# Stacked query and key parts of the narrow attentions: four transfers a head, and six buffers in the banded one

**Profiler page.** One profiled execution on the slowest core, in us unless ns is written; L12 is line 12 of the kernel. 1 busy time (PEld: TensorE's weight loads), 2 busy tenths in 40 slices (PEclk: granted clock), 3 DMA queues, 4 the chain that ended last, 5 costly groups with the idle time before them and its releaser, 6 DMA issues. The chain is left out here.

```text
span 2369.2 us, 41314 instructions
## 1 busy us (share of the span) xinstructions
PE 1997.0 (84%) x11476; PEld 976.8 (41%) x11495; DVE 1461.6 (62%) x3201; ACT 1101.4 (46%) x2109; POOL 577.2 (24%) x625
## 2 busy tenths in 40 slices
PE   3697499999999999996697599997795588898795
PEld 3354222332232332323454545545563355555553
DVE  5666588888888888853666754434444555553543
ACT  2233327777676777775234323333334244345233
POOL 1454100000000000000554256661474000000375
PEclk7799559999999999997799799997997688877998
DMA  7012100000000000000012000004012201000013
GB/s 244 24 36 64 74 11 11 12 21 12 12 12 20 14 12 11 11 1 19 24 36 64 1 1 1 1 1 143 25 45 55 84 35 38 31 32 19 14 45 83
DMA packets 64115, 82.71 MB, mean 35 GB/s; under 512 B 10307, under 2 KB 49859, under 8 KB 63427
## 3 DMA queue, kind: packets, MB, share of 16 engines
q1 hardware_dynamic: 51842, 59.02, 7.5%
q0 software_dynamic: 9984, 20.47, 3.2%
q10 hardware_dynamic: 2112, 1.05, 0.1%
HBM read 58.28 MB, written 21.76 MB: 34 GB/s over the span
## 5 line engine op out<-in xcount | busy, mean ns | idle before, releaser
L1356 DVE TENSOR_REDUCE full_part_max<-ps 128x1 f32<-128x512 f32 x1024 | 635.1, 682 | 101.3 <-PE ps L1249 100.0
L1342 ACT ACTIVATE full_p<-ps 128x512 f32<-128x512 f32 x1024 | 538.8, 601 | 268.7 <-PE ps L1262 266.7
L1249 PE MATMUL ps<-full_ks,full_qs 72*128 72x512 bf16 x1024 | 403.8, 402 | 22.8 <-DMA full_ks<-ones_bf 22.8
L1262 PE MATMUL ps<-full_qs,full_ks 75*128 75x512 bf16 x1024 | 385.5, 387 | 9.4 <-issue 5.0
L1275 PE MATMUL ps<-full_p,full_vh 128*32 128x512 f32 x2048 | 277.1, 613 | 0.8 <-ACT full_p L1342 0.7
L1262 PEld LDWEIGHTS ps<-full_qs,full_ks 75*128 75x128 bf16 x1024 | 97.8, 98 | 315.6 <-ACT full_p L1342 236.3
L1342 ACT ACTIVATE window_p<-ps 128x384 f32<-128x384 f32 (+1 forms) x256 | 117.7, 480 | 176.7 <-PE ps L1240 173.5
L1356 DVE TENSOR_REDUCE window_top<-ps 128x1 f32<-128x384 f32 (+1 forms) x256 | 133.7, 538 | 81.4 <-PE ps L1240 80.7
L1249 PEld LDWEIGHTS ps<-full_ks,full_qs 72*128 72x128 bf16 x1024 | 101.0, 99 | 186.1 <-DVE full_part_max L1356 91.0
L1220 POOL COPY full_vh<-xn 128x128 f32 (+1 forms) x16 | 4.6, 296 | 678.9 <-PE ps L1275 678.8
L1747 POOL TENSOR_TENSOR wide_total<-wide_total,wide_p 128x512 f32<-128x512 f32 x112 | 143.2, 1278 | 71.1 <-ACT wide_p L1845 64.7
(11 more groups left out here) (542 smaller groups left out, 3283.5 us busy)
## 6 DMA issues: line engine op xcount, KB each, us to landing
full_qs<-parts_scratch SPq DMA_DIRECT2D x48, 96.0 KB
full_ks<-parts_scratch SPq DMA_DIRECT2D x48, 96.0 KB
window_qs<-parts_scratch SPq DMA_DIRECT2D x48, 96.0 KB
window_ks<-parts_scratch SPq DMA_DIRECT2D x48, 96.0 KB
L_w<-in_L_ffn_W SPq DMA_DIRECT2D x2, 2048.0 KB, 12.9
L_b<-in_L_ffn_b SPq DMA_DIRECT2D x2, 2048.0 KB, 12.0
parts_scratch<-full_in_parts SPq DMA_DIRECT2D x6, 512.0 KB, 3.6
xn_scratch<-xn SPq DMA_DIRECT2D x12, 256.0 KB, 2.3
```

The lines of the kernel that those rows point to most:

```text
L1249: last = nc.tensor.matmul(bank, qs[t.s][0:ROWS, qt * P:(qt + 1) * P], ks[t.s][0:ROWS, keys], start=True, stop=not head.MASKED)
L1262: last = nc.tensor.matmul(bank, ks[t.s][:, kt * P:(kt + 1) * P], qs[t.s][:, queries], start=True, stop=not head.MASKED)
L1342: nc.scalar.activation(p[:, ring, p_cols], exp_bank(t, v)[:, 0:queries.stop - queries.start], ACT.Exp, scale=w.scale).then_inc(exp_ready, 1)
L1356: nc.vector.tensor_reduce(to[:, u:u + 1], max_bank(t, u)[:, 0:keys.stop - keys.start], AX.X, ALU.max).then_inc(max_taken, 1)
```

**Starting point.**

- median of 3 runs: 2375.46 us (2365.17 to 2376.2)
- profiled execution, its own time: 2371.02 us
- its span in the trace: 2369.2 us
- granted TensorE clock, mean of the span: 0.891
- PE busy: 1997.0 us, 84%
- DVE busy: 1461.6 us, 62%
- ACT busy: 1101.4 us, 46%
- full attention, first matmul on stacks to last scores: 285.8 to 1087.1 us
- banded attention, the same: 1867.9 to 2156.3 us

**Computes.**

```python
def _L0_attn_b_ref(x, W_qkv, b_qkv, W_out, b_out):      # the full attention, x: 2048 tokens of 128
    qkv = x @ W_qkv + b_qkv                              # H = 16 heads of d = 8
    q, k, v = jnp.split(qkv, 3, axis=2)
    ...
    energy = jnp.einsum('bqhe,bkhe->bqhk', q, k)
    attn = jax.nn.softmax(energy, axis=-1) / sqrt(E)
    out = jnp.einsum('bihv,bvhd->bihd', attn, v)
    ...
    return out @ W_out + b_out

def _window_attention(x, w_in, b_in, w_out, b_out):      # the banded attention, WINDOW = 128
    ...
    scores = jnp.einsum('bhqd,bhkd->bhqk', q, k) * scale
    allowed = jnp.abs(diff) <= WINDOW
    scores = jnp.where(allowed[None, None, :, :], scores, NEG)
    attn = jax.nn.softmax(scores, axis=-1)
    ctx = jnp.einsum('bhqk,bhkd->bhqd', attn, v)
    ...
    return x + out

x = x + _L0_attn_a_ref(_layernorm(x, axis=-1))           # causal mean
x = x + _L0_ffn_ref(_layernorm(x, axis=-1), ...)         # mixture of 8 experts, top 2
x = x + _L0_attn_b_ref(_layernorm(x, axis=-1), ...)      # full, narrow heads
x = x + _L0_ffn_ref(_layernorm(x, axis=-1), ...)
x = x + _L1_attn_a_ref(_layernorm(x, axis=-1), ...)      # 2 wide heads
x = x + _L1_ffn_ref(_layernorm(x, axis=-1), ...)
x = x + _L1_attn_b_ref(_layernorm(x, axis=-1), ...)      # banded, narrow heads
x = x + _L1_ffn_ref(_layernorm(x, axis=-1), ...)
return x
```

**Change tried.** The scratch in DRAM is laid out by head, then by part. The keys' 72 rows come in one transfer instead of three of 24 rows; the queries' stay three transfers. The number of buffers of stacks and of `vh` becomes a constant of the head class: 3 in the full attention as before, 6 in the banded one. The stack is asked for RING // 3 heads ahead: one in the full attention, two in the banded one, where the two first stacks and six rows of ones are now issued at the start.

```diff
--- before.py
+++ after.py
@@ -996,7 +996,7 @@
             for X in range(2):
                 sp.wait_ge(third_ready, NB * (X + 1))
                 for j in range(3):
-                    sp.dma_start(m.parts_dram[X, j], parts[:, X, j, :]).then_inc(parts_stored, 16)
+                    sp.dma_start(m.parts_dram[X, :, j], parts[:, X, j, :]).then_inc(parts_stored, 16)
             sp.wait_ge(parts_stored, 6 * 16)
 
 
@@ -1007,7 +1007,7 @@
     MAX_UNITS = NT * (T // BANK)
     EXP_UNITS = NT * (T // BANK)
     PV_GROUPS = NT
-    P_RING, P_COLS = 4, T
+    P_RING, P_COLS, RING = 4, T, 3
     MASKED = False
 
 
@@ -1051,7 +1051,7 @@
     MAX_UNITS = NT
     EXP_UNITS = NT
     PV_GROUPS = NT // 4
-    P_RING, P_COLS = 8, 3 * P
+    P_RING, P_COLS, RING = 8, 3 * P, 6
     MASKED = True
     LATE_AT, COPY_AT, TURN_AT, NEG_AT = 1, 2, 5, 11
     EARLY, MAX_OVER = 6, 10
@@ -1109,7 +1109,7 @@
 
 
 
-    RING = 3
+    RING = head.RING
     stacked = [m.sem(f"{name}_stacked{r}") for r in range(RING)]
     ones_set = m.sem(f"{name}_ones_set")
     v_set = m.sem(f"{name}_v_set")
@@ -1182,26 +1182,28 @@
             def stack(t):
 
                 if not t.below(RING):
-                    sp.wait_ge(scores_ready, (t.j - 2) * V)
-                rows = m.parts_dram[:, :, bass.ds(t.j * HD, HD), :]
+                    sp.wait_ge(scores_ready, (t.j - (RING - 1)) * V)
+                parts = m.parts_dram[:, bass.ds(t.j, 1)]
                 for i in range(3):
-                    block_rows = slice(i * 3 * HD, (i + 1) * 3 * HD)
-                    sp.dma_start(qs[t.s][block_rows, :],
-                                 rows[0, i].unsqueeze(0).to_broadcast([3, HD, T])).then_inc(stacked[t.s], 16)
-                    sp.dma_start(ks[t.s][block_rows, :],
-                                 rows[1]).then_inc(stacked[t.s], 16)
+                    sp.dma_start(qs[t.s][i * 3 * HD:(i + 1) * 3 * HD, :], parts[0, :, i].to_broadcast([3, HD, T])
+                                 ).then_inc(stacked[t.s], 16)
+                sp.dma_start(ks[t.s][0:ROWS, :], parts[1].rearrange("o i d t -> (o i d) t").unsqueeze(0)
+                             .to_broadcast([3, 3 * HD, T])).then_inc(stacked[t.s], 16)
 
             def put_neg(t):
                 sp.wait_ge(neg_copied, t.j + 1)
                 sp.dma_start(qs[t.s][ROWS:AUG, :].rearrange("a (i p) -> a i p", p=P), neg_row[:]
                              ).then_inc(neg_rows, 16)
 
+            AHEAD = RING // 3
+
             def step(t):
-                if not t.is_at(LAST):
-                    stack(t.shifted(1))
+                if not any(t.is_at(LAST - a) for a in range(AHEAD)):
+                    stack(t.shifted(AHEAD))
                 put_neg(t)
 
-            stack(Step(0, 0, RING))
+            for a in range(AHEAD):
+                stack(Step(0, a, RING))
             for r in range(RING):
                 sp.dma_start(ks[r][ROWS:AUG, :].rearrange("a (i p) -> a i p", p=P), m.ones_bf[0:3 * NT, :]
                              ).then_inc(ones_set, 16)
@@ -1216,7 +1218,7 @@
 
             def copy_v(t):
                 if not t.below(RING):
-                    pool.wait_ge(pv_done, (t.j - 2) * G)
+                    pool.wait_ge(pv_done, (t.j - (RING - 1)) * G)
                 nc.gpsimd.tensor_copy(vh[:, t.s, :, 0:HD], m.v[:, :, bass.ds(t.j * HD, HD)]).then_inc(v_ready, 1)
 
             def step(t):
@@ -1243,7 +1245,7 @@
                 qt, keys, mask = head.max_unit(u)
                 bank = max_bank(t, u)[:, 0:keys.stop - keys.start]
                 if u == 0:
-                    pe.wait_ge(stacked[t.s], t.turn * 6 * 16)
+                    pe.wait_ge(stacked[t.s], t.turn * 4 * 16)
                 if not (t.is_at(0) and u < BANKS):
                     pe.wait_ge(max_taken, t.j * U + (u + 1 - BANKS))
                 last = nc.tensor.matmul(bank, qs[t.s][0:ROWS, qt * P:(qt + 1) * P], ks[t.s][0:ROWS, keys],
@@ -2059,7 +2061,7 @@
     m.nrope = sb("nrope", [P, 1])
     m.cos = sb("cos", [P, NT, ROT])
     m.sin = sb("sin", [P, NT, ROT])
-    m.parts_dram = nc.dram_tensor("parts_scratch", (2, 3, D, T), BF16, kind="Internal").ap()
+    m.parts_dram = nc.dram_tensor("parts_scratch", (2, HEADS, 3, HD, T), BF16, kind="Internal").ap()
     m.xn_dram = nc.dram_tensor("xn_scratch", (T, D), F32, kind="Internal").ap()
     m.y_dram = nc.dram_tensor("y_scratch", (K * T + SLOT_TILES * P, D), F32, kind="Internal").ap()
     return m
```

**Estimate beforehand.** The prediction took TensorE to set the end in the banded attention, idling mostly in one wait for stacks. Sum: 2375.5 - 32 - 15 + 3.6 - 1.5, about 2330 us, within 2308 to 2352.

**After the run.** The kernel now needs 2.6% less time.

The kernel after takes 2312.08 us, median of 4 runs (2308.92 to 2316.43), against 2375.83 us before; the ratio is 0.9741, 95% interval 0.9714 to 0.9768. The profiled execution took 2310.06 us, with a span of 2308.2 us: 61.0 us less than the span of before.

What follows compares the result with a forecast made beforehand.

Steps and rivals of the forecast that it cites:

- The wait would vanish, 32 us: Banded attention: with six buffers asked two heads ahead, TensorE's wait for stacks at the early maximum matmul vanishes, minus 32 us.
- Some of the slow stretches would go with it, 15 us: Banded attention: some slow stretches of TensorE's matmuls (0.53 for 0.33 us) go with the gaps, minus 15 us, least sure term.
- a gap of 1.67 us as harmless: Banded attention, kernel before: after a gap of 1.67 us the matmuls start at the fast pace; after 3.21 us, slow.
- The start of the banded attention, plus 3.6 us: First matmul waits for the last row of ones, behind fourteen issues instead of nine, 0.73 us each: plus 3.6 us.
- The full attention, minus 1.5 us for fewer issues: Start of the full attention: seven issues replace nine, minus 1.5 us.
- its stacks cost nothing later: Full attention after its start: stacks land during a head of about 50 us, so four transfers or six cost nothing.
- The other side: Banded attention: unpaused TensorE gets the low clock for most of the stage, time near 2400 us; chance of slower 0.03.
- Its price of 6 us a head: Banded attention at the low clock, 0.53 for 0.33 us: a head takes about 6 us more than now for its work.

**Why the prediction was right in direction and short in size.**

**The main cause.** Before, TensorE stood once a head in the banded attention, 1.5 to 3.6 us, for the stack of the head after next, and this cost twice: the idle time, and a lower clock for the matmuls behind it. Over twelve steps (217.99 us before, 152.50 us after) the two are 30.7 us and 34.8 us. Asking for the stack earlier, into six buffers, removes both. With six buffers alone, old layout and six transfers a head, the kernel took 2309.53 us; with the new layout and four transfers alone it took 2382.24 us; both together 2312.08 us; the medians of before lie at 2369 to 2376 us.

The forecast was 2330 us, in a range of 2308 to 2352. That 2312 lies in it is in part luck: the gain from the clock was 26 us larger than its term, and the starts and the stores together cost 11 us more than theirs. With the first of these errors alone the time would have been about 2304 us, below the range.

**The wait would vanish, 32 us: right.** The page had 32.2 us of it on the matmuls of the maxima, and after the change there is none behind the start; the idle time fell by 30.7 us in twelve steps and 1.5 us in the rest of the stage.

**Some of the slow stretches would go with it, 15 us: right mechanism, under half the size.** The prediction expected some of the slow matmuls to speed up once the gaps were gone. In twelve steps that was 34.8 us, and the end of the stage gave 6.6 us more (matmuls from the fourteenth negated-maximum transfer to the last scores busy 42.57 us before, 35.93 after), 41 us in all. Two experiments show that the clock hangs on the pause. With the wait of the kernel before filled by 14 useless matmuls a head, the stacks landing as before, the granted clock was 1.00, twelve steps took 185.72 us, and the kernel 2334.89 us. Waits of up to 1.46 us were left there, and the clock stayed at 1.00. With 14 pauses of 2.38 us put into the kernel after, 33 us in all, it took 2392.92 us, 80.8 us more. The step that failed was a reading of the timeline: the prediction took a gap of 1.67 us as harmless, since the first matmul behind it was still fast. The rows that follow it in the kernel before say otherwise:

```profile
2015.07 0.28 PE L1249 MATMUL ps<-window_ks,window_qs 72*128 72x256 bf16 x1 [1.67 <-DMA window_ks<-parts_scratch]
...
2016.13 0.39 PE L1262 MATMUL ps<-window_qs,window_ks 75*128 75x384 bf16 x1
...
2017.94 0.53 PE L1249 MATMUL ps<-window_ks,window_qs 72*128 72x384 bf16 x1
...
2023.40 0.27 PE L1240 MATMUL ps<-far,ident_bf 128*128 128x256 bf16 x1
2023.51 0.33 PE L1262 MATMUL ps<-window_qs,window_ks 75*128 75x384 bf16 x1
```

The matmuls of 384 columns slow to 0.53 us one to three us after the gap, and are at 0.33 us again 8 us after it. This gap, too, had its slow stretch. An estimate from numbers of the kernel before would have had the size: the busy time of a step times its granted clock is 13.87 x 0.92 us in the quickest and 17.05 x 0.75 us in the longest, 12.8 us either way, against 18.2 us that a step took on average. Twelve steps make 65 us of this, where the prediction had 47 us for the whole stage.

The Trainium skill, "TensorE: Matmul & The Clock Gate", section "HAM oscillation — how this bites in real kernels", describes this pattern: a wait for a transfer, of about 3 to 5 us, in each round of a loop brings TensorE back to half rate each time, and the extra time is half of the time spent at it. Here waits of 1.5 to 3.6 us in the kernel before, and pauses of 2.38 us put into the kernel after, already did it. By the rule on the extra time, as an estimate, a mean clock of 0.83 over 217.99 us is 34% of it, 74 us, at the low level, and costs 37 us; the trace has 34.8 us, so it agrees.

**The start of the banded attention, plus 3.6 us: too small, it was 9.9 us.** The prediction counted the issues ahead of the first matmul, nine before and fourteen after, at 0.73 us each. What counted was the bytes: two stacks, 576 KB each, now stood ahead of the rows of ones on which the first matmul waits. With the ones issued behind the first stack, the first matmul came 14.3 us after the first issue instead of 21.8. With the same two stacks in eighteen issues (six buffers, six transfers a stack) it came after 22.0 us, so four more issues cost nothing. The other 2.4 us, 14.3 against 11.9 before, come with three more rows of ones ahead of it; what in them takes the time was not told apart. While stacks land, the transfer engines are busy to a fifth in both kernels (share and GB/s are the last two columns):

```profile
1858.00:1867.00 9.00, 0.00 (x0) 0.00 (x0) 0.00 (x0) 0.00 (x0) 0.44 (x2) 0.50 0.19 69
```
```profile
1864.00:1882.00 18.00, 0.00 (x0) 0.00 (x0) 0.00 (x0) 0.00 (x0) 1.23 (x6) 0.50 0.20 68
```

0.19 and 0.20 of 16 engines are the work of three, 3.0 and 3.2. The Trainium skill, "DMA: Bandwidth & Descriptors", section "Why a DMA increments its semaphore by 16 and not by 1", says that the number of engines of a transfer is the largest up to 16 that divides the slowest dimension of both sides. The slowest dimension of these sources is 3, with 24 rows or with 72, which fits the three engines of the trace; no run here changed that dimension. It also fits that four transfers for six changed nothing: the stack has the same bytes on as many engines.

**The full attention, minus 1.5 us for fewer issues: it was plus 0.1 us** (first issue to first matmul 11.96 us before, 12.09 after), by the same error: seven issues instead of nine, but the same bytes. The prediction also said that its stacks cost nothing later, and that was right: 801.2 us before, 801.1 after.

**What was not foreseen:** the six stores into the new layout take 1.6 us longer, in each of the two attentions. The sum of the traces: 64.2 us less in the banded attention, its longer start included, 3.3 us more for the stores; the spans differ by 61.0 us.

**The other side**, that TensorE without its pauses would be granted the low clock for most of the stage and the time be near 2400 us, did not come: twelve unbroken steps ran at 1.00. Its price of 6 us a head does not come out of its numbers either: 12.7 us of work at 0.53 for 0.33 us is, as an estimate, 20.4 us, 4.8 us more than the 15.6 us that the matmuls of a head took before.

**What to carry to other kernels.**

A wait of TensorE that returns each round is priced with the matmuls behind it: compare the busy time of a step times its granted clock with the step as it is (12.8 against 18 us here), and follow the timeline for several us after the gap, not only its first matmul. When transfers at a stage's start are deepened, count the bytes ahead of the one that the first instruction needs, and issue that one first. If a wait can't be removed, useless matmuls in it may already win back the clock (here 36 us of 2371).

**What the runs showed of the hardware that was not expected.**

Pauses of only 2.38 us, once in 16 to 20 us, brought the granted clock to 0.82 over twelve steps; the same pauses of one length gave steps of 16.5 to 19.4 us in neighbouring heads. The issue of the six rows of ones took 9.43 us in the kernel after, one of them alone 4.18 us, where a single one otherwise takes about 0.75 us. There two stacks stood ahead of them; with the ones issued behind the first stack alone the six took 4.60 us. That the queue was full of the stacks ahead fits this and is the likely reason, but no run shows it directly.
